# Joint instruction lists for the first and last three turns of a decoder layer, with unread products in the last ones

### What does this kernel compute?

```python
x = layernorm(x + attn(x))      # causal, 16 query heads on 8 key heads of 64
x = layernorm(x + xattn(x))     # 8 heads over 77 context rows, of which a mask allows up to 5
x = layernorm(x + ffn(x))       # silu(x wg) * (x wu), then wd; 768 wide, weights int32 / 127
```

### Which lines change?

The turns -1, 0 and 1 get one joint list per engine, and so do the turns 31, 32 and 33; the turns between keep the list they had. Within a joint list items of neighbouring turns may stand in any order, and the order of the PSUM banks follows (`FIRST_ITEMS`, `LAST_ITEMS`). The bookkeeping of semaphore counts is rewritten for that. Weight splits are named in the lists one by one (`split_high`, `split_low`), and two semaphores instead of one count those that come late. In the last three turns nine groups of three products of the identity with itself are put into TensorE's list; nothing reads what they write.

```diff
+            def warm(j, k):
+                if j:
+                    pe.wait_ge(s_masked.sem, s_masked.at(b, 4 * j))
+                for _ in range(3):
+                    pe.matmul(s_ps[0][:, 0:P], ident[:, :], ident[:, :], start=True, stop=True)
...
 # TensorE; s, t, u are the turns -1, 0, 1
+            def first_turns(s, t, u):
+                s.fill("nK0")
+                s.fill("nQ0")
+                t.fill("aQ1")
+                t.scores(0)
+                t.fill("aXK")
+                t.fill("aV1")
+                t.fill("aV0")
+                t.scores(1)
+                t.transposed("a", 0)
...
+                t.transposed("a", 4)
+                u.fill("aQ1")
+                t.transposed("a", 5)
+                u.fill("aXK")
+                t.values("a", 4)
+                t.values("a", 5)
+                u.transposed("o", 6)
+                u.scores(0)
+                u.transposed("o", 7)
...
 # TensorE; t, u, v are the turns 31, 32, 33
+            def last_turns(t, u, v):
...
+                u.transposed("o", 6)
+                u.fill("fXOUT")
+                u.transposed("o", 7)
+                u.values("o", 6)
+                u.values("o", 7)
+                t.warm(4, 8)
+                u.fill("fT3")
+                u.fill("oOUT0")
+                u.fill("oOUT1")
+                u.fill("fFFN0")
+                u.fill("fFFN1")
+                u.fill("fFFN2")
+                u.fill("fFFN3")
+                t.warm(4, 7)
+                u.fill("oT10")
+                u.fill("oT11")
+                u.fill("fFFN4")
+                u.fill("fFFN5")
+                u.fill("oXQ0")
+                u.fill("oXQ1")
+                t.warm(4, 3)
+                u.fill("oSIM10")
+                u.fill("oSIM00")
+                u.fill("fDOWN1")
+                u.fill("fDOWN0")
+                t.warm(4, 6)
+                u.fill("oXV")
...
+                v.fill("fXOUT")
+                v.fill("fT3")
+                t.warm(4, 10)
+                v.fill("fFFN0")
...
+                v.fill("fFFN5")
+                t.warm(4, 4)
+                t.warm(4, 11)
+                t.warm(4, 2)
+                t.warm(4, 5)
+                v.fill("fDOWN1")
+                v.fill("fDOWN0")
...
 # ScalarE
+            def first_turns(s, t, u):
+                split_high(4)
+                split_high(5)
+                split_high(6)
+                s.fill("nK0")
+                u.split_context()
+                split_high(7)
+                s.fill("nQ0")
+                split_high(8)
+                t.fill("aQ1")
+                split_high(9)
+                t.fill("aXK")
+                t.exps(0, 0)
```

More of the change, by code:

```diff
@@ L1 @@
+from collections import namedtuple
 from contextlib import ExitStack
@@ L28 @@
 ]
-assert len(ITEMS) % BANKS == 0
+LAST_ITEMS = [
[11 rows of a table added]
+]
+FIRST_TURNS = 3
+LAST_TURNS = 3
+Tensor = namedtuple("Tensor", "b fill scores transposed values warm")
+Scalar = namedtuple("Scalar", "b fill exps probs_out z_high_out context_exps split_x split_context nx_high_out gated_high")
+Vector = namedtuple("Vector", "b fill masked probabilities z_low_out masks context_shift context_probs moments_1 x1 xn "
+                              "nx_low_out moments_2 x2 moments_3 y")
+Pool = namedtuple("Pool", "b both_deviations gated_low x_bias context_low deviation_2 deviation_3 x_low")
 class Signal:
@@ L49, in __init__, with of @@
         self.per_batch = per_batch
-        self.n = 0
-    def begin(self):
-        self.n = 0
+    def of(self, batch):
+        return Steps(self.sem, batch * self.per_batch)
+class Steps:
+    def __init__(self, sem, before):
+        self.sem, self.before, self.n = sem, before, 0
     def next(self):
@@ L58, in next, with so_far, __init__ @@
         return self.sem
[L60 to L65, removed]
+    def so_far(self):
+        return self.before + self.n
 class Iteration:
-    def __init__(self, b, parts, filled, emptied):
+    def __init__(self, b, batches, place):
         self.b, self.r, self.f = b, b - 1, b - 2
[L73 to L77, removed]
+        self.next, self.this, self.other, self.first = [0 <= b + d < batches for d in (1, 0, -1, -2)]
+        self.place = place
     LAG = {"n": -1, "a": 0, "o": 1, "f": 2}
@@ L84, in has @@
     def has(self, name):
[L85 to L89, removed]
+        return name in self.place
     def bank(self, name):
[L92 removed]
+        return self.place[name] % BANKS
     def full(self, name):
[L95 removed]
+        return self.place[name] + 1
     def free(self, name):
[L98 removed]
+        return self.bank(name), self.place[name] // BANKS
     def read(self, *names):
@@ L102, in read, with turns_of @@
         for name in names:
[L103 to L108, removed]
+            counts[self.bank(name)] = max(self.place[name] // BANKS + 1, counts.get(self.bank(name), 0))
+        return list(counts.items())
+def turns_of(batches):
+    names = list(FIRST_ITEMS)
+    for b in range(FIRST_TURNS - 1, batches + 2 - LAST_TURNS):
+        names += [(b, name) for name in ITEMS]
+    names += [(batches + back, name) for back, name in LAST_ITEMS]
+    places = {b: {} for b in range(-2, batches + 2)}
+    for n, (b, name) in enumerate(names):
+        places[b][name] = n
+    return {b: Iteration(b, batches, places[b]) for b in places}
 def decoder_layer(nc, x, xT, ctxT, maskT, wq, wk, wv, wo, b_out, ln_w, ln_b, xwq, xwkv, xwo, wg, wu, wd, out):
@@ L133, in decoder_layer, with calls @@
     PLACES = (((0, S), (1, S)), ((0, S + P), (1, S + P))), (((0, 0), (1, 0)), ((2, 0), (2, S)))
[L135 to L156, removed]
+    turns = turns_of(B)
+    def calls(turn, first_turns, turn_between, last_turns):
+        all_of = [turn(turns[b], turns[b - 1]) for b in range(-1, B + 2)]
+        first_turns(*all_of[:FIRST_TURNS])
+        for t in all_of[FIRST_TURNS:-LAST_TURNS]:
+            turn_between(t)
+        last_turns(*all_of[-LAST_TURNS:])
     with ExitStack() as ctx:
@@ L411, in _ @@
                 load_weight(n)
-            iterations(sp, body)
+            for b in range(-1, B + 2):
+                body(turns[b], turns[b - 1])
             sp.wait_ge(y_stored.sem, y_stored.at(B, 0))
@@ L654, in body @@
[L654 to L659, removed]
+                def warm(j, k):
[3 more added lines that the diff above has]
+                        pe.matmul(s_ps[0][:, 0:P], ident[:, :], ident[:, :], start=True, stop=True)
+                return Tensor(b, fill, scores, transposed, values, warm)
@@ new lines, in turn_between @@
+            def turn_between(t):
+                t.scores(0)
+                t.fill("aXK")
+                t.fill("fXOUT")
+                t.transposed("o", 6)
+                t.fill("aK1")
+                t.fill("aQ1")
+                t.fill("aQ2")
+                t.transposed("o", 7)
+                t.fill("fT3")
+                t.values("o", 6)
+                t.values("o", 7)
+                t.scores(1)
+                t.transposed("a", 0)
+                t.fill("fFFN0")
+                t.fill("oOUT0")
+                t.fill("oOUT1")
+                t.fill("fFFN1")
+                t.fill("fFFN2")
+                t.transposed("a", 1)
+                t.fill("aV1")
+                t.fill("aV0")
+                t.fill("fFFN3")
+                t.scores(2)
+                t.fill("oT10")
+                t.fill("oT11")
+                t.values("a", 0)
+                t.fill("fFFN4")
+                t.transposed("a", 2)
+                t.fill("aQ3")
+                t.fill("fFFN5")
+                t.fill("oXQ1")
+                t.transposed("a", 3)
+                t.fill("oXQ0")
+                t.values("a", 1)
+                t.fill("oSIM10")
+                t.scores(3)
+                t.fill("oSIM00")
+                t.values("a", 2)
+                t.values("a", 3)
+                t.fill("nQ0")
+                t.fill("nK0")
+                t.fill("fDOWN1")
+                t.fill("fDOWN0")
+                t.transposed("a", 4)
+                t.fill("oT201")
+                t.fill("oXV")
+                t.fill("oT200")
+                t.transposed("a", 5)
+                t.fill("oT211")
+                t.fill("oT210")
+                t.values("a", 4)
+                t.fill("oXPV0")
+                t.values("a", 5)
+                t.fill("oXPV1")
@@ new lines, in last_turns @@
+            def last_turns(t, u, v):
+                t.fill("aK1")
+                t.probs_out("o", 6, 0)
+                t.exps(0, 0)
+                t.probs_out("o", 6, 1)
+                t.fill("aQ1")
+                t.probs_out("o", 7, 0)
+                t.probs_out("o", 7, 1)
+                t.exps(0, 1)
+                t.split_context()
+                t.exps(1, 0)
+                t.z_high_out("o", 3)
+                t.fill("aXK")
+                t.exps(1, 1)
+                t.fill("fT3")
+                t.exps(2, 0)
```

(385 more changed lines are left out.)

669 lines of the change are left out of this document (389 added, 280 removed), and 16 rows, old and new, of tables (FIRST_ITEMS, LAST_ITEMS).

### Where does the old version spend its time?

The page is one execution under the profiler, slowest core; times in us unless marked ns, Lnnn a source line. Parts: engine busy times, 40 slices in busy tenths (PEclk is TensorE's granted clock), DMA queues, the critical chain, the costliest instruction groups (busy, mean ns, idle before and its releaser), DMA issues.

```text
span 2073.6 us, 50472 instructions
## 1 busy us (share of the span) xinstructions
PE 2012.6 (97%) x18112; PEld 1850.6 (89%) x18112; DVE 1540.1 (74%) x5708; ACT 1323.6 (64%) x3992; POOL 375.8 (18%) x624
## 2 busy tenths in 40 slices
PE   6899999999999999999999999999999999999976
PEld 5689999999999999999999999999999999999976
DVE  4577777777777777777777777777777777777764
ACT  6766666766666666666666666666666666666642
POOL 2111121121121111111111121211121211121111
PEclk9999999999999999999999999999999999999997
DMA  4100000000000000000000000000000000000000
GB/s 154 31 13 12 21 8 21 18 21 12 18 13 17 21 18 14 19 13 16 19 21 18 12 17 13 21 18 20 14 14 15 18 21 18 12 22 8 13 6 11
DMA packets 49605, 41.18 MB, mean 20 GB/s; under 512 B 19536, under 2 KB 47568, under 8 KB 49360
## 3 DMA queue, kind: packets, MB, share of 16 engines
q1 hardware_dynamic: 49360, 37.96, 6.4%
HBM read 29.56 MB, written 8.39 MB: 18 GB/s over the span
## 4 chain that ended last, share of the span: by engine, by line
PE 93%; DVE 2%; issue 1%; ACT 0%; POOL 0%; DVEq 0%; POOLq 0%; ACTq 0%
PE gen L419 19%; PE gen L421 18%; PE gen L420 18%; PE s_ps L558 9%; PE z_ps L600 6%; PE gen L506 3%; PE pt_ps L579 3%; PE gen L519 3%; PE gen L515 3%; PE z_ps L602 3%; PE pt_ps L580 3%; PE pt_ps L584 3%; PE gen L486 2%; PE gen L477 1%; PE gen L530 1%
## 5 line engine op out<-in xcount | busy, mean ns | idle before, releaser
L738 ACT ACTIVATE SM<-SM,least 128x128 f32<-128x128 f32 (+1 forms) x1024 | 452.1, 447 | 38.4 <-DVE least L1036 38.4
L668 ACT ACTIVATE PT<-pt_ps 128x512 f32<-128x512 f32 (+1 forms) x512 | 238.2, 486 | 243.6 <-PE pt_ps L580 241.9
L1036 DVE CUSTOM_DVE_ANT_0 SM<-s_ps,causal 128x128 f32<-128x128 f32 (+1 forms) x1024 | 314.8, 353 | 23.4 <-PE s_ps L558 12.1
L1049 DVE TENSOR_SCALAR SM<-SM,total 128x128 f32<-128x128 f32 (+1 forms) x1024 | 280.4, 337 | 9.1
L1236 POOL TENSOR_TENSOR H_lo<-gated,H_hi 128x256 fp32r<-128x256 f32 x192 | 141.4, 743 | 536.8 <-ACT H_hi L668 536.7
L721 ACT ACTIVATE gated<-gen 128x256 f32<-128x256 f32 x192 | 73.6, 384 | 213.1 <-PE gen L421 212.9
L558 PE MATMUL s_ps<-KT,QT 64*128 64x128 f32 (+1 forms) x2048 | 203.8, 338 | 3.9 <-DVE least L1036 3.2
L738 ACT ACTIVATION_READ_ACCUMULATOR SM<-SM,least 128x1 f32 x1024 | 196.6, 192 | 0.0
L1013 DVE SCALAR_TENSOR_TENSOR gated<-gated,gen 128x256 f32<-128x256 f32 x192 | 81.0, 422 | 125.7 <-ACT gated L721 125.5
L558 PEld LDWEIGHTS s_ps<-KT,QT 64*128 64x128 f32 x2048 | 149.6, 190 | 24.4 <-issue 9.9
L600 PE MATMUL z_ps<-PT,Vt 128*64 128x256 f32 x1024 | 168.1, 399 | 1.6 <-DVE Z_lo L1057 1.6
(11 more groups left out here) (183 smaller groups left out, 6508.4 us busy)
## 6 DMA issues: line engine op xcount, KB each, us to landing
xT_in<-in_xT SPq DMA_DIRECT2D x32, 256.0 KB, 2.9
x_in<-in_x SPq DMA_DIRECT2D x32, 256.0 KB, 2.8
out<-rows SPq DMA_DIRECT2D x32, 256.0 KB, 2.2
ctx_in<-in_ctxT SPq DMA_DIRECT2D x32, 77.0 KB, 2.8
mask_in<-in_maskT SPq DMA_DIRECT2D x32, 77.0 KB, 2.7
SX<-in_wq SPq DMA_DIRECT2D x1, 512.0 KB, 6.5
rows<-in_wv SPq DMA_DIRECT2D x1, 512.0 KB, 7.3
xwk<-in_xwkv SPq DMA_DIRECT2D x1, 512.0 KB, 7.9
```

Of the source, the lines that this page charges most:

```text
L668: return act.activation(o, i, ACT.Copy)
L738: ins = act.activation(part, part, ACT.Exp, scale=-1.0, bias=least[:, i % 4, n:n + 1], accum_out=total[:, i % 4, n:n + 1])
L1036: ins = dve.tensor_tensor_reduce(SM[:, i % 4, at:at + keys], s_ps[bank][:, col:col + keys], causal[:, S - keys:S], -SCALE, -3 * NEG, ALU.a ...
L1049: ins = dve.tensor_scalar(part, part, total[:, i % 4, n:n + 1], None, ALU.mult)
```

### How long did it take before?

| | |
|---|---|
| measured, median | 2075.12 us |
| profiled execution | 2075.36 us, span 2073.6 us |
| TensorE (PE) busy | 2012.6 us, 97% |
| VectorE (DVE) busy | 1540.1 us, 74% |
| ScalarE (ACT) busy | 1323.6 us, 64% |
| GpSimd (POOL) busy | 375.8 us, 18% |
| mean granted clock of TensorE | 0.990 |

### Did it help?

The edit saved 1.2% of the run time.

The changed kernel takes 2049.11 us (median of 4, 2048.64 to 2049.62) beside 2073.72 us of the kernel before (median of 4): ratio 0.9881, 95% interval 0.9868 to 0.9893, 24.6 us less. Its profiled execution has a span of 2047.8 us, the one of before 2073.6 us, so the two traces differ by 25.8 us.

The account below looks back on a forecast made before the run. The prediction took TensorE to bound the kernel in the whole turns. It summed 8 us (start) + 3 us (order at the end) + 4 us (unread products) = 15 us off 2075.1, predicting 2060 us, range 2049 to 2071.

Parts of the forecast that it names:

- 29 turns of 62.1 us stay as they are: Whole turns, 120.7 to 1921.8 us: TensorE is busy 62.06 of 62.10 us at full clock, so no change there.
- I take a third of the 24 us: 8 us: Start, 8 to 120.7 us: TensorE idles 14.7 and 9.3 us; the joint list was to save 8 us.
- Splits 6 and 7 ahead of the first K and Q copies may give back about 4 us: Start: these weight splits wait for loads ahead of ScalarE's first K and Q copies, a possible loss of about 4 us.
- Waits for normalised rows cost 5.6, 3.7 and 1.9 us; the output projection ahead of the first feed-forward product, 3 us: Last two turns: output projection placed ahead of the first feed-forward product, so normalisation runs under them, saving 3 us.
- The products save half of what the low clock can cost, 4 us: End, 1984.6 to 2061.5 us, clock 0.90 and 0.79: unread products were to save 4 us of 10 us.
- A group takes about a third of a microsecond: Last turns: three short unread products to a group, about a third of a microsecond, fitting into waits at nearly no cost.
- The last 6 us behind TensorE stay: Very end of the kernel: the 6 us after TensorE's work were to remain unchanged.

### Why the forecast had the side right and the start too small

**The main cause.** Of the 24.6 us, 22.4 are won ahead of the first scores of turn 2, which moved from 120.7 to 98.3 us, by two things that need each other. The new order puts the projections of V, Q and K between the scores and their transposes in TensorE's list, so that it has ready products while the softmax runs; and six weight splits, of which two stood there before, are done in ScalarE's list before the first softmax, while weights land and ScalarE has little else. ScalarE's exponentials of the first batch then take 26.1 us in place of 44.0. The new order with the old split places brought 7.6 us, the old order with the new places 1.6 us, both together 22.4. Within the new order, putting those six splits back cost 11.8 us, all of it in the first batch's turn, and putting back the seven later ones 5.4 us, most of it in the second's. The new order was moved in the lists of all engines at once, so no run shows what TensorE's list does by itself.

**"29 turns of 62.1 us stay as they are": right.** From the first scores of turn 2 to those of turn 31 it is 1801.0 us, before 1801.1.

**"I take a third of the 24 us: 8 us": the step that was mis-sized.** TensorE's idle time between 8 us and the first scores of turn 2 fell from 24.0 to 7.1 us, so 16.9 us were won and not 8. The forecast had the facts for it: it said that VectorE and ScalarE have room, and its row had ScalarE busy for 31.4 of the 52 us from 8 to 60, but it then took a share by feel. Another 5.6 us were left out of the sum: TensorE's busy time for the same products fell from 88.8 to 83.1 us, since with fewer stalls only 6.0 us of it ran at the half clock and not 15.5, which is 4.7 of the 5.6 us. The forecast had the granted clock of 0.87 in its row and priced it only at the other end of the kernel.

**"Splits 6 and 7 ahead of the first K and Q copies may give back about 4 us": the wait was seen, its price was wrong.** TensorE does wait 4.0 us for the K copy, and its first scores come at 20.16 us, 6.0 us later than before. The first softmax row begins only 2.6 us later, at 23.31 us, since before it had waited in VectorE's list behind two weight splits, ahead of the first of which VectorE stood idle for 9.15 us, up to 18.40 us, for its high half. The Trainium skill says that ScalarE and VectorE work off their queues strictly first in, first out ("TensorE: Matmul & The Clock Gate", section "Architectural detail: the array is 16× 32×32, not 1× 128×128"); the 9.15 us agree. What stood ahead of the copies is the very part that won most: with those splits back in their old places the scores begin at 15.1 us again and the softmax at 21.7 us, and turn 2 begins 11.8 us later.

**"Waits for normalised rows cost 5.6, 3.7 and 1.9 us; the output projection ahead of the first feed-forward product, 3 us": the size fits, one wait was misread, and the gain is not told apart from the spread.** The 3.7 us were no wait for normalised rows but for the low half of the attended context, which the cross-attention's output projection reads. That wait fell most, to 1.5 us, with and without the unread products. Of the true waits for normalisation the 5.6 us stayed (4.9 us, and 5.8 without the products), and the 1.9 us gave way to a wait for the gating of the feed-forward, 1.7 us without the products and 1.0 with them. From the first scores of turn 31 to the end the kernel took 151.8 us before and 148.6 us after. But five other kernels with the same lists there, products included, took 146.4, 146.7, 147.4, 147.6 and 150.2 us. All six with the products lie below the one trace of before, by 1.6 to 5.4 us. With the first three turns put back the kernel measured 0.9970 of the time before (0.9954 to 0.9985), which is 3 to 10 us for the order and the products together; the forecast had 7 for the two.

**"The products save half of what the low clock can cost, 4 us": not found in the time.** Without the nine groups the kernel took 2050.0 us, ratio 0.9880 (0.9865 to 0.9895) against 0.9881 (0.9868 to 0.9893) with them, and the end took 148.6 us either way. From the last batch's output projection to its first down projection the granted clock was 0.79 before and 0.79 after. With the products it still fell in the second-last turn, and it was at the half clock behind the 4 us in which the last batch waits for its own normalisation, a wait that no group stands in. A gain of 1 or 2 us stays possible: the intervals of the two ratios leave about 4 us either way, and from the last batch's output projection to the end the two traces without the groups took 36.1 and 36.6 us, the six with them 32.7 to 35.1.

**"A group takes about a third of a microsecond": too short, without effect.** A group took 0.83 us at the full clock and 1.49 us at the half clock; each of its float32 products runs as two instructions (27 products, 54 more rows). They fit all the same: the wait behind one fell from 1.36 to 0.65 us, behind another from 1.50 to 0.23 us.

**"The last 6 us behind TensorE stay": right.** From the start of VectorE's last addition of the residual to the end it is 6.0 us in both.

The sum was 15 us for 24.6 measured: 8 where 22.4 came, and 7 where 3.2 did. The time lies 0.1 us inside the low edge of the range, and that is luck: the start's 14 us above the forecast would have left the range, had the end not stayed 4 us below it.

### What carries over to other kernels?

In a start-up, look for work that does not depend on the long chain and stands in the middle of it, and for an earlier time when its engine has little to do: six weight splits on ScalarE, moved ahead of the first softmax, were worth 11.8 us in the new order, although the softmax began 1.6 us later for it. An engine's long idle time is not yet a price: VectorE stood 9.15 us at a weight split before, and with 9.70 us of it back and the seven later splits in their new places the softmax still began earlier. The order of the items, which gives the bounding engine ready work, and the places of work on the engine that feeds it have to be changed together: apart they gave 7.6 and 1.6 us, together 22.4. And where a stretch shows a clock under 1.00, price the removal of its stalls twice, once for the idle time (16.9 us here) and once for the work that then runs at the full clock (some 4.7 us).

### What did the runs show of the hardware?

Short products put into waits did not reliably hold TensorE's clock up here: over the 12 us from the start of the last batch's output projection the granted clock was 0.66 in the changed kernel and 0.66, 0.66, 0.67, 0.84 and 0.86 in five others with the same list, 0.64 in the one without the products and 0.67 in the kernel before. The fall comes at a different place of the same list from one trace to the next, and the length of the last turns goes with it, by up to 3.8 us: in the shortest, 146.4 us, TensorE was busy at the half clock for 6.2 us, in the longest, 150.2 us, for 18.1 us. The Trainium skill says that the monitor behind the clock runs free of the kernel's start ("TensorE: Matmul & The Clock Gate", section "Part 1: The HAM clock gate"); the spread of 3.8 us agrees with that, but no run here shows it to be the cause. A difference of some 2 us at the end of this kernel is therefore not to be read from a single pair of traces.
